# Layer 0 attention with queries projected once and in a new order; layer 3 attention with distance and mask added by TensorE

### What does this kernel compute?

```python
# layer 0: 8 heads of 64, full softmax
qs, ks, vs = (to_heads(q), to_heads(k), to_heads(v))
q = q / jnp.sqrt(jnp.asarray(D, q.dtype))
s = jnp.einsum('qhd,khd->qhk', qch, kch, precision=HIGHEST)
...
return attn @ w_out + b_out
# layer 3: one head of 128, causal, with a distance term
scores = jnp.einsum('bid,de,bje->bij', x, W_qk, x) * scale
scores = scores + (j - i) * jnp.asarray(SLOPE, x.dtype)
scores = jnp.where(causal, -jnp.inf, scores)
attn = jax.nn.softmax(scores, axis=-1)
v = jnp.einsum('bjd,ed->bje', x, W_v) + b_v
return jnp.einsum('bij,bje->bie', attn, v)
```

### What was edited?

Layer 0: a pair's queries are projected with both heads at once; a DMA lays the two halves exchanged beside them, for the scores of either head. Only the first pair projects the exchanged halves too (`"o"`). The reciprocal row sums are spread over 64 columns a head by ScalarE and then transposed, six blocks, where matmuls against a broadcast column were used. Queries of the next pair come in step 0, its keys in step 11, values and sums in step 1, the value products in steps 3 to 8, their scaling in step 9; the output projection works by single tiles, spread over steps 10, 11, 0 and 2, and the side jobs move with it.

Layer 3: distance and mask lie in bf16 in two parts and are added by two matmuls with the identity ahead of the scores in the same PSUM buffer; VectorE takes the maximum straight from there, and ScalarE the exponential. ScalarE also does all copies of transposed probabilities, queries and values. Side jobs and projections (now in steps 4 and 5) follow the scores of a step. Gathers go by half sequences, and GpSimd issues them around the roots in another order; the sums over gathered results follow by halves in all layers. The table is built earlier, by `distances()` ahead of layer 2's norms.

Constants, then TensorE, layer 0:

```diff
 N0 = NPAIR * HALVES
 KB = TP // 32
-BURST = 2
+BURST = 3
```

```diff
-                head = slice(hp * P + (i // 2) * DH0, hp * P + (i // 2 + 1) * DH0) if kind == "q" else \
-                    slice(hp * P + i * DH0, hp * P + (i + 1) * DH0)
+                pair = slice(hp * P, (hp + 1) * P)
+                if kind == "q":
+                    ins = mm(ring.t[:, 0:HALF], W["wq"][:, pair], xs(b, i * HALF, HALF))
                 for j in range(2):
-                    if kind == "q":
-                        ins = mm(ring.t[DH0 * j:DH0 * j + DH0, 0:HALF], W["wq"][:, head], xs(b, i % 2 * HALF, HALF))
+                    if kind == "o":
+                        ins = mm(ring.t[DH0 * j:DH0 * j + DH0, 0:HALF],
+                                 W["wq"][:, hp * P + DH0 * (1 - j):hp * P + DH0 * (2 - j)], xs(b, i * HALF, HALF))
                     if kind == "k":
-                        ins = mm(ring.t[DH0 * j:DH0 * j + DH0, 0:HALF], W["wk"][:, head], xs(b, j * SC, HALF))
+                        ins = mm(ring.t[DH0 * j:DH0 * j + DH0, 0:HALF],
+                                 W["wk"][:, hp * P + DH0 * i:hp * P + DH0 * (i + 1)], xs(b, j * SC, HALF))
                 if kind == "v":
                     for j in range(3):
-                        ins = mm(ring.t[:, j * P:(j + 1) * P], xs(b, (3 * i + j) * P, P), W["wv"][:, hp * P:(hp + 1) * P])
+                        ins = mm(ring.t[:, j * P:(j + 1) * P], xs(b, (3 * i + j) * P, P), W["wv"][:, pair])
 ...
                 if r < 2:
-                    moved("P0q", n, 2 * x)
-                    moved("P0q", n, 2 * x + 1)
+                    for i in range(2):
+                        moved("P0q", n, i)
+                        if n == 0:
+                            moved("P0o", n, i)
+                    if n:
+                        pe.wait_ge(q_in, 32 * n)
                     moved("P0k", n, x)
                 ring = wide[g % 2]
                 opened(ring)
                 for j in range(2):
-                    ins = mm(ring.t[:, j, 0:SC], qT[DH0 * j:DH0 * j + DH0, n % 2, x, t * P:(t + 1) * P],
+                    ins = mm(ring.t[:, j, 0:SC], qT[DH0 * j:DH0 * j + DH0, n % 2, (x + j) % 2, t * P:(t + 1) * P],
                              kT[DH0 * j:DH0 * j + DH0, n % 2, x, 0:SC])
                 filled(ring, ins, ("S0", g))
 ...
+            def scale_turn(n, rings):
+
+                pe.wait_ge(scales_ready, n + 1)
+                for half, ring in enumerate(rings):
+                    opened(ring)
+                    o = ring.t[:, 0, :] if ring in wide else ring.t[:, :]
                     for j in range(3):
-                        for x in range(2):
-                            r = 2 * (3 * half + j) + x
-                            ins = mm(turn[half].t[DH0 * x:DH0 * x + DH0, j * P:(j + 1) * P],
-                                     rsum0[:, r:r + 1].to_broadcast([P, DH0]), ident[:, :])
-                    filled(turn[half], ins, ("R0", n, half))
-
-            def out_proj(b, i):
-                if i == 0:
+                        t = 3 * half + j
+                        ins = pe.transpose(o[:, j * P:(j + 1) * P], rs0[:, t * P:(t + 1) * P], ident[:, :])
+                    filled(ring, ins, ("R0", n, half))
 ...
                 scores(g)
-                if r == 0:
+                if r == 0 and n + 1 < NPAIR:
+                    for i in range(2):
+                        project0(n + 1, "q", i, turn[i])
+                if r == 1:
                     for i in range(2):
                         project0(n, "v", i, accs[i])
-                if r == 1 and n:
-                    scale_turn(n - 1)
+                    if n:
+                        scale_turn(n - 1, turn)
                 if BURST <= r < BURST + 6 and n:
                     values(n - 1, r - BURST)
-                if 8 <= r < 10 and n + 1 < NPAIR:
-                    for i in range(2):
-                        project0(n + 1, "q", 2 * (r - 8) + i, turn[i])
-                if r == 10 and n + 1 < NPAIR:
+                if r == 11 and n + 1 < NPAIR:
                     for i in range(2):
                         project0(n + 1, "k", i, turn[i])
-                for b, i in out_jobs(g):
-                    out_proj(b, i)
+                for b, t in out_jobs(g):
+                    out_proj(b, t)
                 side_turns("A0", g)
-            scale_turn(NPAIR - 1)
```

TensorE, layer 3:

```diff
-                ring, n = wide[t % 2], (t + 1) * P
+                    for half in range(2):
+                        moved("A3u", b, half)
+                ring, off = wide[t % 2], (NT - 1 - t) * P
+                parts, w = widths3(t)
                 opened(ring)
-                for half in range(2):
-                    w = min(HALF, n - half * HALF)
-                    if w > 0:
-                        ins = mm(ring.t[:, half, 0:w], uT3[:, b % 2, t * P:(t + 1) * P], xs(b, half * HALF, w))
+                for i in range(parts):
+                    mm(ring.t[:, i, 0:w], ident16[:, :], bias3[:, off + i * w:off + (i + 1) * w], True, False)
+                    mm(ring.t[:, i, 0:w], ident16[:, :],
+                       bias3[:, TP:TP + 32].unsqueeze(1).to_broadcast([P, w // 32, 32]), False, False)
+                    ins = mm(ring.t[:, i, 0:w], uT3[:, b % 2, t * P:(t + 1) * P], xs(b, i * w, w), False, True)
                 filled(ring, ins, ("S3", b, t))
 ...
+            pe.wait_ge(consts_ready, 5)
             for s in range(NTT + 3):
                 if s < NTT:
                     scores3(*divmod(s, NT))
+                if s % NT >= PROJECT and s < NTT - NT:
+                    project3(s // NT + 1, s % NT - PROJECT)
+                side_turns("A3", s)
                 if 2 <= s < NTT + 2:
                     b, t = divmod(s - 2, NT)
-                    pe.wait_ge(probs_ready, s - 1)
+                    moved("S3", b, t)
                     turn_rows(p3[:, t % 3, :], ("T3", b, t), t + 1)
                 if s >= 3:
                     values3(*divmod(s - 3, NT))
-                if s % NT == PROJECT and s < NTT - NT:
-                    project3(s // NT + 1)
-                side_turns("A3", s)
```

DMA queue and GpSimd:

```diff
             for n in range(NPAIR):
+                if n + 1 < NPAIR:
+                    for i in range(2):
+                        sp.wait_ge(*free_of["P0q", n + 1, i])
+                    for j in range(2):
+                        sp.dma_start(qT[DH0 * j:DH0 * j + DH0, (n + 1) % 2, 1, :],
+                                     qT[DH0 * (1 - j):DH0 * (2 - j), (n + 1) % 2, 0, :]).then_inc(q_in, 16)
                 for i in range(2):
                     sp.wait_ge(*free_of["P0v", n, i])
```

```diff
+                        if layer == 3 and what[0] == "A" and b + 1 < B:
+                            gather_results(m, b + 1, (1,))
+                        if layer in (1, 2) and what[0] == "A" and b + 1 < B:
                             gather_results(m, b + 1)
                         if what[0] == "A":
                             shift(layer, b)
+                        if layer == 3 and what[0] == "A" and b + 2 < B:
+                            gather_results(m, b + 2, (0,))
 ...
+                x, hi, lo = oneh[:, :, :, :].rearrange("p a b c -> p (a b c)"), bias3[:, 0:TP], bias3[:, TP:TP + 32]
+                step(pl.iota(x, pattern=[[1, TP]], base=-(NT - 1) * P, channel_multiplier=-1,
+                             allow_small_or_imprecise_dtypes=True))
+                step(pl.tensor_scalar(x, x, 0.5, None, ALU.mult))
+                step(pl.tensor_scalar(hi, x, 1536.0, None, ALU.add))
+                step(pl.tensor_copy(x[:, P:P + 32], hi[:, 0:32]))
+                step(pl.tensor_scalar(x[:, P:P + 32], x[:, P:P + 32], -1536.0, None, ALU.add))
+                step(pl.tensor_tensor(lo, x[:, 0:32], x[:, P:P + 32], ALU.subtract))
+                step(pl.tensor_scalar(hi, hi, -1536.0, None, ALU.add))
+                pl.affine_select(out=hi, in_=hi, compare_op=ALU.is_ge, fill=NEG,
+                                 base=(NT - 1) * P, pattern=[[-1, TP]], channel_multiplier=1).then_inc(consts_ready, 1)
```

ScalarE, layers 0 and 3:

```diff
+            def scales(n):
+
+                act.wait_ge(sums_ready, n + 1)
+                if n:
+                    for i in range(4):
+                        act.wait_ge(*free_of["O0", n - 1, i])
+                act.activation(rs0.rearrange("p (r d) -> p r d", d=DH0), rsum0.unsqueeze(2).to_broadcast([P, HALVES, DH0]),
+                               ACT.Copy).then_inc(scales_ready, 1)
+
+            def scale_turned(n, rings):
+                for half, ring in enumerate(rings):
+                    o = ring.t[:, 0, 0:HALF] if ring in wide else ring.t[:, 0:HALF]
+                    evac(ring, ("R0", n, half), rs0[:, half * HALF:(half + 1) * HALF], o)
 ...
                 n, r = divmod(g, HALVES)
+                if r == 1 and n:
+                    scales(n - 1)
+                if r == 2 and n:
+                    scale_turned(n - 1, turn)
                 from_max()
                 if g >= 2:
```

(210 more changed lines are left out.)

65 lines of the change are left out of this document (33 added, 32 removed).

### What does the profiler show before the change?

The page is one execution under the profiler, slowest core; times in us unless marked ns, Lnnn a source line. Parts: engine busy times, 40 slices in busy tenths (PEclk is TensorE's granted clock), DMA queues, the critical chain, the costliest instruction groups (busy, mean ns, idle before and its releaser), DMA issues. The chain is left out here.

```text
span 1820.7 us, 41332 instructions
## 1 busy us (share of the span) xinstructions
PE 1432.3 (79%) x15444; PEld 1032.3 (57%) x15456; DVE 1123.2 (62%) x2964; ACT 770.5 (42%) x1985; POOL 458.8 (25%) x453
## 2 busy tenths in 40 slices
PE   4889898898885777995857883799256787899896
PEld 2445555555544765764845661799145534688854
DVE  2787787777783535576427876554366323578757
ACT  1555454554550444562214551465123231378711
POOL 4000000000000444200540100454662013434274
PEclk8899999999996787997878996799677898999998
DMA  5131222212124120032215001123114000012211
GB/s 84 36 71 37 61 55 60 57 39 69 46 62 124 49 52 18 11 143 68 57 37 174 10 19 44 47 71 64 36 34 135 18 1 1 11 45 60 52 52 52
DMA packets 97078, 98.43 MB, mean 54 GB/s; under 512 B 17910, under 2 KB 76583, under 8 KB 96373
## 3 DMA queue, kind: packets, MB, share of 16 engines
q1 hardware_dynamic: 86965, 75.46, 15.7%
q0 software_dynamic: 9920, 20.34, 4.9%
HBM read 52.26 MB, written 18.31 MB: 39 GB/s over the span
## 5 line engine op out<-in xcount | busy, mean ns | idle before, releaser
L469 PE MATMUL wide<-shared 128*128 128x128 f32 (+2 forms) x3104 | 436.3, 362 | 35.0 <-ACT shared L1402 20.5
L469 PEld LDWEIGHTS wide<-shared 128*128 128x128 f32 (+2 forms) x3104 | 273.5, 181 | 132.5 <-issue 70.7
L469 PE MATMUL accs<-shared 128*128 (+6 forms) x2762 | 275.1, 266 | 60.7 <-DVE shared L2071 47.2
L469 PEld LDWEIGHTS accs<-shared 128*128 128x128 f32 (+2 forms) x2762 | 251.2, 172 | 73.7 <-issue 45.7
L1402 ACT ACTIVATE shared<-wide,attn_w 128x746 f32<-128x746 f32 x192 | 169.7, 884 | 229.0 <-DVE attn_w L1921 228.7
L1282 POOL TENSOR_TENSOR rstd<-ve,nhalf 128x6 f32<-128x6 f32 x35 | 47.0, 1343 | 816.5 <-DVE ve L1799 804.5
L1921 DVE TENSOR_REDUCE attn_w<-wide 128x1 f32<-128x746 f32 x192 | 177.8, 926 | 118.1 <-PE wide L469 117.7
L1258 POOL DMA_INDIRECT shared<-xs,idx x172 | 176.3, 1025 | 284.2 <-PE turn L724 149.8
L1402 ACT ACTIVATE shared<-wide,shared 128x128 f32<-128x128 f32 x564 | 158.5, 377 | 102.5 <-PE wide L469 68.9
L1899 DVE STREAM_TRANSPOSE shared<-shared 128x768 f32<-128x768 f32 x192 | 185.5, 966 | 0.0
L1274 POOL DMA_INDIRECT shared<-ys,pos_i x138 | 143.0, 1036 | 101.4 <-DMA ys<-shared 46.5
(11 more groups left out here) (314 smaller groups left out, 2187.2 us busy)
## 6 DMA issues: line engine op xcount, KB each, us to landing
attn_w<-w_sh SPq DMA_DIRECT2D x128, 96.0 KB, 2.1
attn_w<-attn_w SPq DMA_DIRECT2D x128, 96.0 KB, 2.1
ys<-shared SPq DMA_DIRECT2D x172, 64.0 KB, 1.5
shared<-in_L2w SPq DMA_DIRECT2D x32, 256.0 KB, 5.2
xs<-xn SPq DMA_DIRECT2D x14, 384.0 KB, 3.0
shared<-in_L3w SPq DMA_DIRECT2D x20, 256.0 KB, 5.4
shared<-in_L0w SPq DMA_DIRECT2D x16, 256.0 KB, 5.6
shared<-in_L1w SPq DMA_DIRECT2D x16, 256.0 KB, 4.6
```

What stands on the lines that cost most here:

```text
L469: return pe.matmul(o, l, r, start=start, stop=stop)
```

### How fast was the old version?

| what | before |
|---|---|
| median of 3 runs (lowest to highest) | 1821.15 us (1820.88 to 1821.2) |
| profiled execution, its span | 1822.44 us, 1820.7 us |
| TensorE matmul busy | 1432.3 us (79 %) |
| VectorE busy | 1123.2 us (62 %) |
| ScalarE busy | 770.5 us (42 %) |
| GpSimd busy | 458.8 us (25 %) |
| mean granted TensorE clock | 0.896 |
| layer 0 attention, first to last row maximum | 50.3 to 544.1 us |

### Faster or slower?

Run time went down by 1.5%.

The changed kernel takes 1794.03 us (median of 4 runs, 1789.79 to 1798.28) beside 1821.18 us before (also of 4): a ratio of 0.9851, 95 % interval 0.9832 to 0.987, or 27 us less. The profiled execution took 1791.75 us, its span is 1790.0 us. The forecast was 1776 us, range 1752 to 1800.

The account below looks back on a forecast made before the run. TensorE was taken to set layer 0 attention's pace, VectorE and the gathers to bound layer 3 attention. From 1821 us, 30 us for layer 0 and 15 us for layer 3 were subtracted, giving 1776 us, range 1752 to 1800.

Parts of the forecast that it names:

- 2.2 us of TensorE work less per pair: Layer 0 attention: queries projected once (1.5 us instead of 3.0) and row sums turned by six transposes (0.7 us less).
- 1.9 us of it on the path: Layer 0 attention: expected gain per head pair on the path, 16 x 1.9 = 30 us.
- the loop of maximum and exponential: Layer 0, steps 2, 9 and 10: holding little but scores, TensorE will wait there for this loop; no separate size.
- up to 1.7 us of idling: Layer 0, per pair: TensorE's wait for VectorE to scale the values, ahead of queries, moves to a later step.
- a loop of ScalarE and VectorE: Layer 0, steps 9 to 2: 1.8 us more per pair, 29 us in all, about 1835 us; chance of slower 0.03.
- Booked were 15 us: Layer 3 attention, bound by VectorE and gathers: total gain of its terms, 15 us.
- The FFN norm's wait: Layer 3: reciprocal root queues on GpSimd behind six gathers instead of twelve; wait 12.9 to some 5 us, 8 us gained.
- the second sequence's wait for gathers: Layer 3: the second batch's combination waited 6.1 us for gathers; about 4 us go.
- the first root's wait: Layer 3: the half-batch gather issued ahead of the first root costs some 3 us.
- the distance additions: Layer 3: up to 1.0 us per tile leaves VectorE, partly under other waits; about 6 us gained.

### Why the time came out in the range and layer 0's share did not

**The outcome.** The kernel got 27 us faster, 1821.18 to 1794.03 us, and the cause is layer 3's part, with the gathers and sums by half sequences: with that part alone, on the old layer 0, the kernel takes 1794.16 us, which is all of the gain. Layer 3 became 22.1 us shorter, about half of it by the order of the gathers.

**Layer 0: the work went, the time did not.** The prediction counted 2.2 us of TensorE work less per pair, 1.9 us of it on the path, 30 us over 16 pairs. The first number was right: queries take one step of 1.56 us instead of two of 1.51, the row sums 0.82 instead of 1.53, about 2.2 us together. The step that failed is the second, that 1.9 us a pair stay on the path. A pair without output or side jobs did go from 30.13 to 28.16 us, but a batch of four took 128.45 us instead of 128.55, since its second pair grew from 32.35 to 37.85. From first to last row maximum TensorE's busy time fell by 21.2 us and its idle time rose by 18.9.

**The main cause of layer 0's loss** is the output projection in its new place. Its last two tiles are made in step 2 of a batch's second pair, in the accumulators that the value products need in step 3. VectorE empties them only after step 3's maximum and transposition, TensorE stands for 2.39 us, and the granted clock is then 0.50 in the value products. With the additions put ahead of the maximum, nothing else changed, these pairs take 31.3 us instead of 36.8 to 37.9 and the kernel 1777.12 us, 17 us less. The granted clock of that stretch is then 1.00. The Trainium skill (TensorE: Matmul & The Clock Gate, Part 1, "What's actually happening") says that a clock gate passes half or all of the pulses, by how busy TensorE has been; the trace agrees, with 0.50 behind the wait and 1.00 in the same stretch without it.

**A smaller one** is that the next pair's keys are projected in step 11. Their copy on ScalarE queues behind that step's exponential, and the next scores wait for it, 1.32 us in the pair shown. With the keys in step 10 the kernel takes 1786.7 us, 7 us less; pairs with a side job in step 10 wait there instead. With both moves it takes 1766.68 us, 27 us less than the change as made; by these medians that is about the 30 us that the prediction had booked for layer 0.

**What the prediction said of the losses.** It expected TensorE to wait for the loop of maximum and exponential in the thin steps 2, 9 and 10, and for that kept 1.9 us a pair of 2.2 us of work and up to 1.7 us of idling. Waits came, but at the ends of two other queues: VectorE's additions behind step 3's transposition, and ScalarE's key copy behind step 11's exponential. Both could be read from the program order of the kernel after: an addition that comes a step late, and a copy that is placed after the exponential while its user is the next instruction of TensorE. The prediction also left out that a stop of TensorE costs twice, once as the wait and again at half clock. Its rival, a loop of ScalarE and VectorE that makes the kernel slower than before, 1835 us, did not come.

**Layer 3: right mechanism, sized too small.** Booked were 15 us, measured 22.1. The FFN norm's wait fell from 12.9 to 2.5 us (10.4, booked 8), the second sequence's wait for gathers from 6.1 us to nothing (booked 4), the first root's wait grew from 1.48 to 3.89 us (2.4, booked 3). Putting the whole gathers back cost 10.7 us of that stretch and made the kernel 1802.16 us. The remaining 11.4 us were booked at 6, the part of the distance additions that was thought not to lie under other waits. VectorE was busy for 15.7 us with all 36 of these operations in the kernel before, so they alone could give 11.4; whether they did, or the copies that went to ScalarE and the new order of the steps, no run shows.

The sum landed inside the range because layer 0's miss of 28 us was partly met by layer 3's 7 us more and by 6 us outside these two stretches, of which 4 lie between them and 2 behind layer 3. The kernel with the old layer 0 shows about the same there (6.5 us), so they do not come from layer 0; their cause stays open. The 4 us are hardly clear of the spread: from layer 0's last maximum to layer 3's first gather the profiled executions with the new layer 3 took 729.5 to 733.1 us, the one before 733.7. So it was partly luck that the time came out in the range: two misses of opposite sign met.

### What carries over to other kernels?

When TensorE's work is cut in a stage where it is 90 % busy, ask for each buffer it fills who empties it and what that engine does first: a short addition or copy queued behind a maximum, transposition or exponential can take back the whole gain. Move work into a step only with the emptying of its buffer placed ahead of the next long operations of the engine that empties it. Where one engine both issues gathers and computes a small value that others wait for, split the gathers so that the small value queues behind few of them.

### What was not expected of the hardware?

A wait of 2.4 us on TensorE ahead of value products was followed by a granted clock of 0.50 (the lower of its two levels, 1.2 GHz) from 205 to 207 us, so that the scores at its end took 1.42 us instead of 0.90. Over layer 0 the granted clock fell from 0.98 to 0.95 although TensorE had less to do. As an estimate from these two numbers, with TensorE taken as busy while its clock was low, the extra time at half clock is (0.05 - 0.02) x 2 x 491.5 = 29 us, half of which, 15 us, is lost; added to the 21.2 us by which the busy time fell, it gives about the 35 us (16 x 2.2) of work that the change took from TensorE. The clock is rounded to two digits, so the estimate is good to some 5 us.
